# Turning h2 into rows and routing it in one product of 135 columns

**Profiler page.** The page is one execution under the profiler, slowest core; times in us unless marked ns, Lnnn a source line. Parts: engine busy times, 40 slices in busy tenths (PEclk is TensorE's granted clock), DMA queues, the critical chain, the costliest instruction groups (busy, mean ns, idle before and its releaser), DMA issues.

```text
span 519.4 us, 11211 instructions
## 1 busy us (share of the span) xinstructions
PE 478.7 (92%) x3578; PEld 374.6 (72%) x3579; DVE 333.8 (64%) x851; ACT 224.1 (43%) x384; POOL 232.7 (45%) x420
## 2 busy tenths in 40 slices
PE   2866999999999999997999997999999999999985
PEld 2533555564656555576778877999999999999972
DVE  5569768787888798376766663444444445444457
ACT  3211666756666666764244442333233233333310
POOL 8505203364477656786367200344344334334340
PEclk9965999999999999999999999999999999999999
DMA  4836302243041401315941107677777777777778
GB/s 107 244 126 226 124 29 101 84 125 129 26 144 46 160 28 64 105 46 191 331 116 41 42 0 274 262 268 278 279 255 275 275 255 279 288 262 273 264 239 288
DMA packets 56907, 90.23 MB, mean 174 GB/s; under 512 B 8667, under 2 KB 34322, under 8 KB 56722
## 3 DMA queue, kind: packets, MB, share of 16 engines
q1 hardware_dynamic: 48134, 72.11, 39.3%
q0 software_dynamic: 4736, 10.05, 6.2%
q10 hardware_dynamic: 4000, 7.61, 4.5%
HBM read 21.72 MB, written 13.08 MB: 67 GB/s over the span
## 4 chain that ended last, share of the span: by engine, by line
PE 45%; DMA 3%; DVE 3%; SPq 2%; issue 1%; ACTq 1%; ACT 1%; DVEq 0%
PE ps_b L1937 12%; PE ps_mx L1909 10%; PE ps_s L1909 10%; PE ps_s L1846 6%; PE ps_mx L1822 3%; PE ps_o L1822 3%; DMA y_in<-results 2%; PE ps_o L1901 2%; SPq L293 1%; DMA h2T<-w_up 1%; ACTq L1513 1%; DVE hid_s L1118 1%; SPq L540 1%; PE ps_o L1973 0%; DVE tok_s L972 0%
## 5 line engine op out<-in xcount | busy, mean ns | idle before, releaser
L718 POOL DMA_INDIRECT results<-x_all x76 | 73.9, 972 | 143.6 <-DVE x_all L1271 131.5
L1537 ACT ACTIVATE act_g<-ps_mx 128x512 f32<-128x512 f32 x76 | 45.4, 598 | 110.4 <-PE ps_mx L1909 109.6
L1265 DVE TENSOR_TENSOR hid<-act_g,ps_s 128x512 f32<-128x512 f32 x76 | 52.3, 688 | 60.4 <-ACT act_g L1537 32.8
L787 DVE TENSOR_REDUCE mx<-ps_mx 128x4 f32<-128x1024 f32 x60 | 73.1, 1218 | 15.2 <-PE ps_mx L1626 15.2
L1361 ACT ACTIVATE probs<-ps_s 128x1024 f32<-128x1024 f32 x64 | 65.4, 1022 | 38.1 <-PE ps_s L1657 37.6
L664 POOL DMA_INDIRECT rows_sorted<-x_all,pos x64 | 65.1, 1017 | 26.1 <-issue 16.6
L1937 PE MATMUL ps_b<-w_down,hid 128*128 x608 | 74.2, 275 | 0.9 <-DVE x_all L1271 0.9
L1937 PEld LDWEIGHTS ps_b<-w_down,hid 128*128 128x128 f32 x608 | 70.8, 192 | 1.1 <-issue 1.1
L1909 PE MATMUL ps_mx<-rowsT,h2T 128*128 128x256 f32 x456 | 69.3, 287 | 2.1 <-DVE rowsT L1258 2.1
L1676 PE MATMUL ps_o<-probs,V 128*32 128x256 f32 x512 | 68.9, 389 | 0.0
L1909 PE MATMUL ps_s<-rowsT,h2T 128*128 128x256 f32 x456 | 66.0, 279 | 0.0
(11 more groups left out here) (286 smaller groups left out, 730.7 us busy)
## 6 DMA issues: line engine op xcount, KB each, us to landing
h2T<-w_gate SPq DMA_DIRECT2D x38, 512.0 KB
h2T<-w_up SPq DMA_DIRECT2D x38, 512.0 KB
x_all<-rows_sorted SPq DMA_DIRECT2D x38, 130.0 KB, 2.3
y_in<-results SPq DMA_DIRECT2D x8, 512.0 KB, 9.1
QS<-split_q_hi SPq DMA_DIRECT2D x14, 256.0 KB
KS<-split_k_hi SPq DMA_DIRECT2D x14, 256.0 KB
x<-in_L_attn_x_dram SPq DMA_DIRECT2D x1, 2048.0 KB, 8.0
h2T<-h2c SPq DMA_DIRECT2D x8, 256.0 KB, 2.4
```

Of the source, the lines that this page charges most:

```text
L718: pool.indirect_dma_start(results, bass.IndirectOffsetOnAxis(ap=rows_in[k][:, m, ID_COL:ID_COL + 1].bitcast(U32), axis=0), y_rows[k][:, m, ...
L787: dve.tensor_reduce(mx[h][:, c // 2, :].rearrange("p (e g) -> p e g", e=2)[:, :, 2 * (c % 2):2 * (c % 2) + 2], bank, AX.X, ALU.max)\
L1265: dve.tensor_tensor(hid[par][:, 2 * h:2 * h + 2, :].rearrange("p c t -> p (c t)"), act_g[h][:, :], up_ps[h], ALU.mult)\
L1537: act.activation(act_g[h][:, :], gate_ps[h], ACT.Silu).then_inc(s["silu_done"], 1)
```

**Timings so far.**

| what | value |
|---|---|
| median of 3 runs | 522.55 us (519.55 to 522.98) |
| profiled execution | 521.13 us, its span 519.4 us |
| TensorE busy | 478.7 us (92%) |
| VectorE, ScalarE busy | 333.8 us (64%), 224.1 us (43%) |
| stretch 132 to 150 us, in the loop: TensorE, VectorE, ScalarE busy | 18.00, 15.51, 12.72 us of 18 |
| stretch 232 to 246 us, after the loop: the same | 10.54, 9.30, 6.63 us of 14 |
| granted clock in these two | 1.00, 0.95 |
| TensorE's waits for VectorE's maxima (L787) with `ps_mx`, 10 to 290 us | 6.7 us, 13 times |

**Task.**

```python
h = _layernorm(x) * (1 + ca) + sa
x = x + ga * attention(h)                       # 8 heads of 16, 16 sequences of 256 rows of 128
h = _layernorm(x) * (1 + cb) + sb               # h2 in the kernel
logits = h.reshape(-1, 128) @ router_w.T        # 7 experts
top_vals, top_idx = jax.lax.top_k(logits, 2)
top_w = softmax(top_vals)
# routed: each row through its 2 experts' SwiGLU (128 -> 512 -> 128), weighted by top_w
# shared: every row through one more SwiGLU
x = x + gb * (routed + shared)
```

**Change tried.** The transposes of h2 (four of 128 columns) and the router's products (four of 7 columns) become four products with the identity and the router's weights side by side as moving operand. Rows and logits of tiles 0 and 1 lie in `ps_b`, those of tiles 2 and 3 in `ps_a`. The work moves to step 6 as a whole, the logits are copied in two instructions after the rows' copy, and the next users of either bank wait for both copies.

```diff
--- before.py
+++ after.py
@@ -116,7 +116,7 @@
         xh2 = sb("xh2", [P, TILES, D])
         h2c = sb("h2c", [D, PT])
         h2T = sb("h2T", [D, PAIRS, PT])
-        rwT = sb("rwT", [D, EXPERTS])
+        turn_route = sb("turn_route", [D, D + EXPERTS])
         logits = sb("logits", [P, TOK_TILES, EXPERTS])
         first_of = sb("first_of", [P, EXPERTS, EXPERTS])
         beats = sb("beats", [P, TOK_TILES, EXPERTS, EXPERTS])
@@ -252,7 +252,7 @@
             s_done exp_done pv_done o_copied ot_done rec_done z_done zt_done zt_copied y_done y_copied bk_done x2_done
             split_high split_low rwT_done rwT_copied gb_chain gb_stored gb_loaded sw_loaded ew_loaded consts2 pads_set pads_stored
             stat2_chain aggr2_done guess2_chain newton2_step rstd2_done stat2_done xh2_centred xh2_done t2_done h2c_copied h2c_free
-            h2t_done h2t_copied lg_done lg_copied wins_done tie_done cmp_done
+            h2t_done h2t_copied lg_copied wins_done tie_done cmp_done
             picks_summed gap_done gap_exped weights_set places_done place_done pos_done route_chain counts_done table_done
             cols_set scattered0 scattered1 padded
             sg_done su_done s_silu s_hid s_down_done s_gated s_added
@@ -346,6 +346,10 @@
 
         SUMMED_ON_PE = (1, 3, 4, 6, 7)
         sum_bank = gate_ps + up_ps + [ps_o[0][:, :]]
+
+        def turned_h2(h):
+
+            return (ps_b, ps_a)[h][:, 0:2 * (D + EXPERTS)].rearrange("p (t d) -> p t d", t=2)
 
         def split_of(p):
             return split_1 if p.no == 1 else split
@@ -851,11 +855,12 @@
                    .then_inc(s["stat2_done"], 1)
 
             def logits_copy(p):
-                dve.wait_ge(s["lg_done"], p.no + 1)
+                dve.wait_ge(s["h2t_copied"], p.no + 1)
                 if isinstance(p.no, int) and p.no == 0:
                     dve.wait_ge(s["lg_copied"], 1)
-                dve.tensor_copy(logits[:, bass.ds(p.no * TILES, TILES), :],
-                                ps_a[:, 0:TILES * EXPERTS].rearrange("p (t e) -> p t e", t=TILES)).then_inc(s["lg_copied"], 1)
+                for h in range(2):
+                    last = dve.tensor_copy(logits[:, p.no * TILES + 2 * h:p.no * TILES + 2 * h + 2, :], turned_h2(h)[:, :, D:D + EXPERTS])
+                last.then_inc(s["lg_copied"], 1)
                 dve.wait_ge(s["lg_copied"], p.no + 2)
                 lg = logits[:, bass.ds(p.no * TILES, TILES), :]
                 own = lg.rearrange("p t (e u) -> p t e u", u=1).broadcast_to([P, TILES, EXPERTS, EXPERTS])
@@ -1065,7 +1070,8 @@
 
             dve.wait_ge(s["rwT_done"], 1)
             dve.tensor_copy(gb_row[:, :], ps_o[1][0:B, 0:D]).then_inc(s["gb_chain"], 1)
-            dve.tensor_copy(rwT[:, :], ps_o[1][:, D:D + EXPERTS]).then_inc(s["rwT_copied"], 1)
+            dve.tensor_copy(turn_route[:, 0:D], ident[:, :])
+            dve.tensor_copy(turn_route[:, D:D + EXPERTS], ps_o[1][:, D:D + EXPERTS]).then_inc(s["rwT_copied"], 1)
 
             q_lo(1, Pair(0, 1), "q", ps_b[:, :])
             q_lo(1, Pair(0, 1), "k", bank_s[1])
@@ -1395,7 +1401,7 @@
                 act.wait_ge(s["h2t_done"], p.no + 1)
                 for h in range(2):
                     last = act.activation(x_all[:, h, bass.ds(p.no, 1), :, 0:D].rearrange("p i t d -> p (i t) d"),
-                                          ps_b[:, h * S:h * S + S].rearrange("p (t d) -> p t d", t=2), ACT.Copy)
+                                          turned_h2(h)[:, :, 0:D], ACT.Copy)
                 last.then_inc(s["h2t_copied"], 1)
 
             def shared_high():
@@ -1633,6 +1639,7 @@
                 if h:
                     pe.wait_ge(s["v_copied"], min(p.no + 2, PAIRS))
                     if exists(p, -3):
+                        pe.wait_ge(s["h2t_copied"], p.no - 2)
                         pe.wait_ge(s["lg_copied"], p.no - 1)
                 elif exists(p, 1):
                     pe.wait_ge(s["klo_done"], p.no + 2)
@@ -1681,6 +1688,9 @@
                 pe.wait_ge(s["o_copied"], 4 * p.no + 2 * h + 2)
                 if h:
                     pe.wait_ge(s["z_done"], 2 * p.no + 1)
+                    if exists(p, -2):
+                        pe.wait_ge(s["h2t_copied"], p.no - 1)
+                        pe.wait_ge(s["lg_copied"], p.no)
                 elif not (isinstance(p.no, int) and p.no == 0):
                     pe.wait_ge(s["x2_done"], p.no)
                 for q in range(2):
@@ -1717,13 +1727,8 @@
             def turn_h2(p):
                 pe.wait_ge(s["h2c_copied"], p.no + 1)
                 for k in range(TILES):
-                    last = pe.transpose(ps_b[:, k * P:k * P + P], h2c[:, k * P:k * P + P], ident[:, :])
+                    last = pe.matmul(turned_h2(k // 2)[:, k % 2, :], h2c[:, k * P:k * P + P], turn_route[:, :], start=True, stop=True)
                 last.then_inc(s["h2t_done"], 1)
-
-            def route_logits(p):
-                for k in range(TILES):
-                    last = pe.matmul(ps_a[:, k * EXPERTS:(k + 1) * EXPERTS], h2c[:, k * P:k * P + P], rwT[:, :], start=True, stop=True)
-                last.then_inc(s["lg_done"], 1)
 
             def places(n, t, kept, to):
 
@@ -1760,12 +1765,6 @@
                         else:
                             pe.wait_ge(s["m_copied"], min(2 * p.no + 3, 2 * PAIRS))
                         places(p.no - 3, TILES, picks, picks_to)
-                    if c == 7 and exists(p, -2):
-                        if exists(p, -3):
-                            pe.wait_ge(s["place_done"], p.no - 2)
-                        else:
-                            pe.wait_ge(s["v_copied"], p.no + 3)
-                        route_logits(p.at(-2))
                     weigh(p, c)
                     if exists(p, -1):
                         if c == 0:
@@ -1782,6 +1781,10 @@
                         if c == 5:
                             turn_x2(p.at(-2), p)
                         if c == 6:
+                            if exists(p, -3):
+                                pe.wait_ge(s["place_done"], p.no - 2)
+                            else:
+                                pe.wait_ge(s["v_copied"], p.no + 3)
                             turn_h2(p.at(-2))
 
 
@@ -1871,17 +1874,16 @@
             pe.wait_ge(s["x2_done"], PAIRS)
             turn_x2(p6, None)
             shared_chunk(1, 0)
+            pe.wait_ge(s["h2t_copied"], PAIRS - 2)
+            pe.wait_ge(s["lg_copied"], PAIRS - 1)
             turn_h2(p6)
-            pe.wait_ge(s["lg_copied"], PAIRS - 1)
-            route_logits(p6)
             shared_chunk(1, 1)
 
             pe.wait_ge(s["h2t_copied"], PAIRS - 1)
+            pe.wait_ge(s["lg_copied"], PAIRS)
             turn_x2(p7, None)
             shared_chunk(1, 2)
             turn_h2(p7)
-            pe.wait_ge(s["lg_copied"], PAIRS)
-            route_logits(p7)
             shared_chunk(1, 3)
```

**Estimate beforehand.** The prediction took TensorE to set the attention loop's pace: 522.55 us, less 1.8 gained in the loop, plus 0.8 lost after it, gives 521.5 us, 8 times in 10 between 518.5 and 524.0.

**Outcome.** New time over old: 1.0072, so slower.

The changed kernel takes 525.82 us (median of 7 runs, 523.24 to 528.93) against 521.2 us for the kernel before on the same chip (7 runs): a ratio of 1.0072, with a 95% interval of 1.0041 to 1.0103. It is slower, by some 3.7 us (0.0072 x 521.2; 2.1 to 5.4 by the interval; the two medians lie 4.6 us apart).

What follows compares the result with a forecast made beforehand.

Steps and rivals of the forecast that it cites:

- TensorE sets the pace, so what TensorE sheds shortens the loop: Attention loop: TensorE busy all 18.00 us from 132 to 150 us; dropping the turn saves at most 3.3 us over six pairs.
- the term of 1.8 us gained: Attention loop: 0.3 us per pair kept out of 0.5 to 0.6 us shed, over six pairs.
- a later copy of the rows: In each loop pair, ScalarE's copy of the rows starts about 0.4 us later, since eight passes end after four.
- the second copy of the logits: In each loop pair, VectorE copies logits twice, some 0.15 us more, behind ScalarE's copy of the rows.
- The merged products cost about what the router's passes cost, 1.0 us: On TensorE, eight passes of 135 columns take some 1.0 us, at 0.12 us per pass whether 7 or 128 columns.
- The two copies behind ScalarE's copy of the rows cost VectorE and TensorE: In the loop, VectorE's two logits copies queue behind the rows' copy, and TensorE waits for them; part of the gain is lost.
- After the loop the turn of the last pair's xh2 waits for the logits of the pair before: 0.75 us: After the loop, the shared bank starts that turn near 238.7, 0.75 us late; 0.8 us of kernel time lost.
- The strongest way to the other side, 525 us: VectorE swallows the loop's gain; copies add 0.2 us in each of eight pairs, the tail 0.8; no chance of its own.
- the clock, put at nothing: The prediction has TensorE at full clock from 132 to 150 us and no term for a fall of the clock.

**Why the prediction was wrong.**

The main cause of the slowdown is the place of the merged products in TensorE's list. They stand ahead of the maxima of step 7, where only the transposes stood before, so these maxima start 1.11 us after the first product instead of 0.59 after the first transpose, and VectorE, which reduces them and then makes the statistics and the logits, runs 0.52 us late. Five pairs of the loop, measured between two turns of xh2 that stay where they were, took 111.66 us instead of 110.12. With the merged products moved behind the maxima and nothing else changed, they took 109.23 us, and the kernel 523.63 against 522.26 us, a ratio of 1.0021 (0.9992 to 1.0049) where the change gave 1.0072. With the router's old products moved ahead of the maxima in the kernel before, and nothing else changed, they took 112.57 us, and the kernel 525.67 against 522.26, a ratio of 1.0064. So the place costs 2.43 us with the merged products and 2.45 with the old ones, and it alone turns the loop's gain of some 0.9 us into a loss. In the profiles two more parts stand beside the loop's 1.54 us: 1.04 us right behind the loop, of which 0.70 is a wait for the shared bank, and 1.63 us over the first routed groups, where the clock fell; what made it fall stays open.

Point by point:

- *TensorE sets the pace, so what TensorE sheds shortens the loop.* This step failed, and with it the term of 1.8 us gained, at 0.3 us for each of six pairs. TensorE did look busy throughout, but VectorE's work behind the maxima ran in lockstep with it, and the router's passes had filled TensorE's time while VectorE reduced. The loop lost 1.54 us. The prediction counted 0.4 us for a later copy of the rows and 0.15 for the second copy of the logits, and nothing for a later start of the maxima, which now stood behind all eight passes.
- *The merged products cost about what the router's passes cost, 1.0 us.* Nearly right: eight passes take 1.11 us (0.14 each), against 0.97 for eight of 7 columns. Yet the gain was about half of the 1.8 us even where it could be had: with the products behind the maxima five pairs of the loop were 0.89 us shorter than before, or 1.1 for six.
- *The two copies behind ScalarE's copy of the rows cost VectorE and TensorE.* Not in the loop's first four pairs: there ScalarE was done some 2 us before VectorE came to the logits (161.44 against 163.53 in one of them). It holds for the sixth pair alone, where VectorE waited 0.64 us for ScalarE, and the stage after the loop began 0.25 us later. Copying the logits ahead of the statistics took the four waits for them away (2.1 us), yet five pairs only fell from 111.66 to 111.03 us: the delay turned into waits for the maxima.
- *After the loop the turn of the last pair's xh2 waits for the logits of the pair before: 0.75 us.* Right: 0.70 us (2.26 from the centring of xh2 to its turn, against 1.56). With the old form after the loop the distance was 1.55 again, but the kernel took 526.76 against 522.26 us, no less than with the change, so its price in time stays unshown.
- *The strongest way to the other side, 525 us.* Close in its time, by luck. It had VectorE swallow the gain and the tail add to it, and named the copies as the reason, in all eight pairs; the reason was the delayed maxima.
- *Left out: the clock, put at nothing.* The profile of the changed kernel lost 1.63 us over the first routed groups, where part of the stretch ran at 1.2 GHz (clock 0.90 from 308 to 325 us against 1.00). All six profiles of altered kernels show that, the two of the kernel before do not. In the profiles it is most of what is left of the 4.7 us by which the span grew, as the loop and what follows it make 2.6. It would also account for a kernel that was no faster in time (522.52 against 522.26 us) though it reached the shared expert's first down product 0.65 us sooner: the one with the products behind the maxima and the old form after the loop. What brings the fall, how often it comes in the other runs, and how much of the 3.7 us it makes stay open.

The rows show the maxima behind the merged products, in the order of TensorE's list: they start right where the products end. The Trainium skill, "TensorE: Matmul & The Clock Gate", section "Step-by-step: what each phase is for", says the same, that only weight loads are pulled ahead and products keep the program's order; the trace agrees, with 1.11 us from the first product to the maxima behind it.

For why 7 and 135 columns cost so nearly the same, the rows point to the weight loads, though no run tried it alone: the router's eight loads took 0.97 us by themselves, 0.12 each. The Trainium skill, "TensorE: Matmul & The Clock Gate", section "LDWEIGHTS (loading the stationary operand)", has the time of a load go by the columns loaded, their number divided by 1.2 in ns, which for 128 columns is an estimate of 0.107 us; the trace's 0.12 lies a little above it.

**What to carry to other kernels.**

When work is merged and moved in an engine's list, ask first what now stands behind it, and which engine waits for that: here 0.5 us ahead of the maxima cost more than merging saved. An engine that is busy all the time can still be paced by another, and work that runs while the other computes is the cheaper for it: here the same products cost 2.4 us more over five pairs ahead of the maxima than behind them. Put a merged product behind whatever feeds the neighbour; here it then gained 0.9 us. And when a variant moves the instruction by which a loop is measured, measure by one that stays: measured by the moved products themselves, the loop seemed to gain 1.58 us, of which 0.89 was real.

**What the runs showed of the hardware.**

- An identical routed stage lost 1.6 us or nothing, by whether the granted clock fell over its first groups (15.5 against 13.9 us for the first four turns of rows). The gaps of TensorE ahead of it were the same in both: 0.78, 0.83 and 1.01 us.
- A subtraction of 4 columns on VectorE took 0.16 us in one profile and 0.55 in another, where it ended at 225.48 with a scatter of GpSimd that ended at 225.49. The Trainium skill, "SBUF — State Buffer", section "SBUF: two separate sides", describes a pair of ports that an instruction of VectorE with two inputs in SBUF, as this one, and one of GpSimd that reads SBUF hold in turn, each for the whole instruction. The 0.55 us fit that, but the 0.16 us ran beside a scatter too (226.51, in one from 226.40 to 227.36). What differs is how far the scatter had come: 0.11 us in the fast case, 0.40 in the slow one. In the eight profiles, 100 to 236 us, no four-column subtraction, product or shift begun up to 0.39 us into a scatter was stretched, and each one begun 0.52 to 0.71 us into it ended 0.02 or 0.03 us before it did; in between, this subtraction was stretched (0.52 to 0.55 us, three times) and the other instructions were not.
